# Two fewer opening dummy matmuls, other places for the rest, and another interleaving of two streams

**Profiler page.** The page is one execution under the profiler, slowest core; times in us unless marked ns, Lnnn a source line. Parts: engine busy times, 40 slices in busy tenths (PEclk is TensorE's granted clock), DMA queues, the critical chain, the costliest instruction groups (busy, mean ns, idle before and its releaser), DMA issues.

```text
span 245.8 us, 5733 instructions; the slowest of 8 cores (244.6 to 245.8 us)
## 1 busy us (share of the span) xinstructions
PE 226.7 (92%) x2161; PEld 174.2 (71%) x2161; DVE 162.6 (66%) x538; ACT 141.3 (57%) x402; POOL 39.3 (16%) x92
## 2 busy tenths in 40 slices
PE   7989879999999998799999999788899988999996
PEld 2457447789999995476678655456788765768995
DVE  4274797777855567986845456998498335666554
ACT  2445476477887764785865335756266555444431
POOL 3333400200000021002013231002243320120000
PEclk9999999999999999999999999999999999999999
DMA  6999999700000000940000000000000000000000
GB/s 129 272 331 340 326 301 325 245 3 0 3 1 4 0 3 0 328 187 3 3 4 0 3 0 0 0 3 0 4 0 3 0 3 0 0 3 3 0 3 21
DMA packets 3921, 17.52 MB, mean 71 GB/s; under 512 B 563, under 2 KB 1459, under 8 KB 3126
## 3 DMA queue, kind: packets, MB, share of 16 engines
q1 hardware_dynamic: 3894, 17.16, 22.0%
HBM read 17.02 MB, written 0.13 MB: 70 GB/s over the span
## 4 chain that ended last, share of the span: by engine, by line
PE 62%; DVE 19%; issue 9%; POOL 4%; ACT 4%; DVEq 0%; POOLq 0%; ACTq 0%
PE ps L932 9%; PE ps L958 8%; PE ps L959 8%; PE ps L546 4%; DVE smx L617 4%; PE ps L428 3%; POOL rstd L409 3%; PE ps L538 3%; DVE p L621 3%; PE ps L504 2%; PE ps L440 2%; PE ps L1877 2%; PE ps L1449 2%; PE ps L1170 1%; PE ps L1440 1%
## 5 line engine op out<-in xcount | busy, mean ns | idle before, releaser
L409 POOL TENSOR_TENSOR rstd<-mv,neghalf 128x1 f32<-128x1 f32 x34 | 18.7, 551 | 149.6 <-DVE mv L405 142.5
L958 PE MATMUL ps<-xnT,w_all 128*128 128x128 f32 x192 | 37.8, 279 | 0.0
L959 PE MATMUL ps<-xnT,w_all 128*128 128x128 f32 x192 | 37.1, 275 | 0.0
L998 ACT ACTIVATE sg<-ps,gate_half 128x128 f32<-128x128 f32 x64 | 24.2, 378 | 11.6 <-PE ps L959 9.3
L932 PE MATMUL ps<-w_all,hT 128*128 128x128 f32 x192 | 30.0, 277 | 0.7 <-DVE acc L1103 0.6
L958 PEld LDWEIGHTS ps<-xnT,w_all 128*128 128x128 f32 x192 | 29.2, 192 | 1.2 <-issue 0.4
L959 PEld LDWEIGHTS ps<-xnT,w_all 128*128 128x128 f32 x192 | 29.2, 192 | 0.0
L428 PE MATMUL ps<-zeros_bf 128*128 128x512 bf16 x83 | 27.0, 391 | 0.0
L932 PEld LDWEIGHTS ps<-w_all,hT 128*128 128x128 f32 x192 | 25.5, 192 | 1.3 <-DVE acc L1103 1.3
L1056 DVE SCALAR_TENSOR_TENSOR hT<-sg,val 128x128 f32<-128x128 f32 x64 | 17.2, 291 | 11.4 <-ACT val L999 11.1
L999 ACT ACTIVATE val<-ps,cols 128x128 f32<-128x128 f32 x64 | 24.2, 379 | 0.0
(11 more groups left out here) (307 smaller groups left out, 429.7 us busy)
## 6 DMA issues: line engine op xcount, KB each, us to landing
w_all<-in_w SPq DMA_DIRECT2D x4, 1536.0 KB, 17.9
w_all<-in_w SPq DMA_DIRECT2D x1, 3076.0 KB, 12.1
w_all<-in_w SPq DMA_DIRECT2D x1, 2048.0 KB, 30.8
w_all<-in_w SPq DMA_DIRECT2D x5, 256.0 KB, 23.9
w_all<-in_w SPq DMA_DIRECT2D x1, 768.0 KB, 27.8
w_all<-in_w SPq DMA_DIRECT2D x1, 512.0 KB, 7.0
wide_bias<-in_wide_bias SPq DMA_DIRECT2D x1, 384.0 KB, 7.9
wt<-in_qw SPq DMA_DIRECT2D x1, 384.0 KB, 23.9
```

What stands on the lines that cost most here:

```text
L409: nc.gpsimd.tensor_tensor(z.rstd, z.mv[:, 1:2], neghalf[:, :], ALU.pow).then_inc(z.sem["rstd"], 1)
L958: nc.tensor.matmul(gate_ps, m.weights(j, "gate"), z.xnT, start=True, stop=True)
L959: nc.tensor.matmul(value_ps, m.weights(j, "value"), z.xnT, start=True, stop=True).then_inc(z.sem["f_psum"], 1)
L998: nc.scalar.activation(z.sg[:, j % 2, :], gate_ps, ACT.Tanh, scale=0.5, bias=gate_half[:, e * 8 + 4 + b:e * 8 + 5 + b])
```

**Timings so far.**

| what | value |
| --- | --- |
| median time | 247.51 us |
| the profiled execution | 247.63 us, its span 245.8 us (cores 244.6 to 245.8) |
| TensorE busy | 226.7 us, 92% of the span |
| VectorE busy | 162.6 us, 66% |
| ScalarE busy | 141.3 us, 57% |
| GpSimd busy | 39.3 us, 16% |
| dummies in the slots (L428) | 83 |
| opening dummies (L1877) | 10 |
| chain that ended last, by engine | TensorE 62%, VectorE 19%, issue 9%, GpSimd 4%, ScalarE 4% |
| granted TensorE clock | 0.999 to 1.000 on every core |

**Task.**

```python
x = x + _L0_attn_ref(_layernorm(x), ...)    # sliding window attention, 16 heads, then a feed-forward
x = x + _L0_xattn_ref(_layernorm(x), ctx_1024, ctx_1024, mask, ...)
x = x + _L0_ffn_ref(_layernorm(x), ...)     # 8 experts, hidden 512, gated
x = x + _L1_attn_ref(_layernorm(x), ...)    # rotary attention
x = x + _L1_xattn_ref(_layernorm(x), ctx_1024, ...)
x = x + _L1_ffn_ref(_layernorm(x), ...)     # dequantised weights plus low rank
x = x + _L2_attn_ref(_layernorm(x), ...)    # attention of the top 25 queries of each head
x = x + _L2_xattn_ref(_layernorm(x), ctx_1024, ...)
x = x + _L2_ffn_ref(_layernorm(x), ...)
x = x + _L3_attn_ref(_layernorm(x), ...)    # linear attention
x = x + _L3_xattn_ref(ctx_1024, ctx_1024, _layernorm(x), ...)
x = x + _L3_ffn_ref(_layernorm(x), ...)     # 8 experts, top 2 of them weighted
```

**Change tried.** Three tables change; no function does. Opening dummies: 8 in place of 10. The slots: before, stream 0 had 35 ones and stream 1 had 48; after, 57 and 36. The five slots in front of the first turning held three dummies in stream 0 and two in stream 1, and hold none after; the two behind it held two and one, and hold one and one. The lists of turns keep their sums (859, 321, 405 and 71 steps), since the steps are the same, but are another interleaving all along; GpSimd and VectorE now begin with stream 1 (their list begins with 0), TensorE lets stream 0 take no step and stream 1 six at first.

```diff
-TURNS = [[0, 3, 1, 1, 5, 1, 1, 3, 3, 1, 6, 1, 2, 3, 1, 3, 4, 5, 1, 1, 5, 1, 1, 6, 4, 1, 4, 1, 2, 1, 6, 1, 2, 13, 1, 2, 8,
...
+TURNS = [[0, 6, 1, 1, 2, 1, 5, 2, 1, 6, 1, 1, 1, 3, 2, 1, 2, 1, 1, 5, 2, 1, 4, 3, 2, 5, 5, 4, 1, 4, 1, 1, 2, 1, 2, 1, 1,
...
-         [0, 1, 3, 1, 3, 4, 5, 5, 4, 3, 1, 1, 7, 8, 6, 1, 2, 1, 1, 1, 1, 3, 3, 2, 3, 2, 1, 2, 1, 1, 1, 1, 4, 4, 3, 1, 1,
...
+         [0, 2, 1, 1, 1, 3, 4, 5, 5, 4, 3, 1, 1, 6, 1, 1, 7, 6, 1, 2, 1, 2, 3, 1, 3, 3, 2, 2, 2, 2, 1, 1, 1, 3, 5, 1, 1,
...
-         [1, 1, 1, 1, 1, 1, 4, 1, 1, 2, 1, 2, 4, 1, 1, 2, 1, 1, 10, 1, 1, 10, 1, 1, 5, 2, 2, 1, 1, 1, 1, 1, 3, 1, 2, 1,
...
+         [0, 1, 1, 1, 1, 1, 1, 5, 6, 4, 3, 1, 1, 2, 1, 8, 1, 1, 10, 1, 1, 4, 2, 1, 2, 1, 1, 1, 1, 3, 1, 2, 1, 2, 1, 1, 2,
...
-         [1, 2, 3, 1, 5, 4, 3, 2, 3, 2, 1, 1, 4, 3, 1, 1, 1, 1, 2, 2, 1, 1, 2, 3, 6, 4, 1, 1, 1, 1, 1, 2, 1, 1, 1, 1]]
...
+         [0, 1, 1, 4, 4, 1, 1, 1, 4, 2, 1, 2, 2, 1, 4, 3, 1, 1, 2, 1, 1, 2, 1, 1, 2, 2, 2, 2, 1, 1, 1, 1, 1, 2, 4, 2, 1,
...
-HUMS = ['10011110000001110000100010100000000000000000010000000000000000000000100010000000000000000101000100000010000000000000000011000011101100000000000000000000000001010000000101000010000001000000001000000001101',
-        '10100100001000000110101001001110000000100100000100100000010100100000011110100000000000000000000000000000011000000100101100111000000000000000000000001000010000001100100001000010000000000010010010011010110']
-
-
-HUM_START = 10
+HUMS = ['00000100001000000011011001111010100010110000000100001011111100100000101001110000000000011100000000000000000001000110110111111000100000000001000000010100000000001100111000000100000000000000000100010110000',
+        '00000100000000100010010100000000000000000000001011001101001000000000010001000000000000000000000000000000000000000000001000000000011010000000000000001000001100001001000111001011001010000000000001100101010']
+
+
+HUM_START = 8
```

**Outcome.** Run time went down by 0.74%.

The changed kernel takes 245.21 us, the median of 14 runs, against 247.51 us before (also 14 runs, 247.41 to 247.65). By the medians that is 2.3 us faster, inside the forecast range and 0.9 us under the forecast of 246.1 us. The recorded ratio of the runs is 0.9926, 95% interval 0.9909 to 0.9943, which stands for a gain of 1.8 us (1.4 to 2.3), and the means of the runs, 245.64 against 247.53 us, differ by 1.9 us. The two readings differ because the 14 runs are of two kinds: ten lie between 244.47 and 245.47 us, and four between 246.89 and 247.42 us. In each of these four, one or two cores show a mean granted TensorE clock of 0.978 or 0.979 and a span of 245.0 to 245.6 us, where the cores at 0.999 or 1.000 have 242.1 to 243.3.

The account below looks back on a forecast made before the run. In the opening TensorE was taken to be held up by its own dummies. 247.5 - 2.0 (opening) + 1.1 (more slot dummies) - 0.5 (interleaving, a guess) = 246.1 us, range 244.2 to 248.2, with 0.63 for faster.

Parts of the forecast that it names:

- the opening: Kernel start: eight dummies let the transposes follow 2.5 us sooner; 0.5 us lost to a slow rate, so 2.0 us gained.
- sixteen more slot dummies: Slots behind the first turnings, 91 dummies for 75: sixteen more cost 3.4 us, a third on the chain, 1.1 us back.
- the interleaving: Order of the two streams' steps: a guessed gain of 0.5 us, since it sets how dummies and steps fill waits.
- The way to a slower time: First stream's scores and values: TensorE stays at the slow rate, work doubles, 249.5 us; any slower result had 0.23.

**Why the forecast of a gain held, and why its size was short by 0.9 us.**

The forecast was a gain of 1.4 us, made of 2.0 from the opening, minus 1.1 for sixteen more slot dummies, plus a guessed 0.5 for the interleaving. The main cause of the measured 2.3 us is double. The shorter opening gives 1.25 to 1.4 us: the kernel before with that part alone took 246.28 us against 247.62, and the changed kernel with it undone took 246.46 against 245.21. The new interleaving and the new places of the slot dummies together give 1.1 to 1.2 us, and only together. So the forecast had the opening right in kind and some 0.6 us too large, and put the other two terms together at a loss of 0.6 us where a gain of about 1.1 was measured. The two errors cancel in part; that the total came within 0.9 us is to that extent luck.

**The opening, forecast at 2.0 us: right in mechanism, too large.** TensorE had been held by its own dummies: its first transpose stood at 7.41 us with its input ready at 4.68. After, it starts at 4.69 us and the scores at 6.18, 2.55 us sooner than before. That an earlier start carries to the end is seen within one execution of the kernel before: its eight cores start the first scores at 7.41 to 8.73 us, and each has its end 237.1 to 237.2 us later. On core 3 the dummies' weight loads of 4.58 us and later already took 0.10 us, on core 1 still 0.15 us at 6.83, so core 3 reached its first transpose earlier (start us, duration us); core 3, then core 1:

```profile
4.58 0.10 PEld L1877 LDWEIGHTS ps<-zeros_bf 128*128 128x128 bf16 x1 [0.16 <-issue]
...
5.88 0.14 PEld L440 LDWEIGHTS ps<-consts,xn 128*128 128x128 f32 x1
```

```profile
6.83 0.15 PEld L428 LDWEIGHTS ps<-zeros_bf 128*128 128x128 bf16 x1 [0.28 <-issue]
7.12 0.14 PEld L440 LDWEIGHTS ps<-consts,xn 128*128 128x128 f32 x1
```

1.24 us at the transpose, and 1.2 us in the spans, 244.6 against 245.8. With the opening changed alone, the latest core started its first scores at 6.89 us, 1.84 us sooner than the latest before (8.73), so up to there the forecast 2.0 us was right within 0.2. What the term missed is that a dip of the clock can follow in mid-run. In the profiled execution of that kernel seven of eight cores were under 1.00, where the kernel before shows 0.999 to 1.000; the four at 0.986 needed 237.8 to 237.9 us from the first scores to the end in place of 237.1 to 237.2, and the longest of their spans is 244.6 us, where the latest starter, at full clock, has 244.0. In two of its four executions the slowest core was at full clock; they took 245.94 and 246.14 us, a gain of 1.6 us, and the other two 246.43 and 246.48. So of the 0.6 us and more that are missing in the median some 0.15 lie ahead of the first scores and about 0.25 went to the clock; the rest is open. The same 1.6 us stand between the changed kernel with the opening undone (246.46 us) and those six executions of the changed kernel in which no core was under 0.999 (mean 244.9). The Trainium skill ("TensorE: Matmul & The Clock Gate", "What's actually happening") says that the window of the monitor behind that clock is free-running and does not start with the kernel; the cores of one execution of the kernel before agree, as the rate rose before 4.6 us on one and after 6.8 us on another.

**The slot dummies, forecast as a cost of 1.1 us: wrong in sign.** The step took the dummies' share of the chain (3.3%) as their price, and a part of it was misread: the five in front of the first turning are 1.83 us of the chain, 0.37 us each and not 0.445, which changes the term by little. The chain, followed back from the last instruction through what released each step, counts a dummy that stands last, also one that stands in a wait which would have been there without it. All 91 taken out of the changed kernel make it 260.6 us, 15.4 us slower; 75 at the old places make it 256.08. Without them the price runs through the granted clock: 0.881 to 0.919, against 0.993 to 1.000 with them. Up to 149 us their absence cost nothing on a core that was read; from there to 195 us it cost 5.0 us, at a clock of 0.50 to 0.51 from 149 to 165 us, and by the end 10.6 us, at a clock of 0.80 from 200 us on. What the sixteen more are worth by themselves, at places made for the new order, was not tried.

**The interleaving, forecast as a gain of 0.5 us by itself: wrong, as it has no value of its own.** With no slots filled the new order is 5.8 us slower than the old (260.6 against 254.81), and with the old slots 9.8 us slower (256.08 against 246.28). The old order with the new slots is 11.6 us slower than with its own (257.87 against 246.28), and no faster than with none (254.81). The clock is not all of that: three cores at a clock of 1.000 still had spans of 250.3 to 250.6 us, against 244.0 on a core at 1.000 with the order's own slots, so some of the dummies stand where they delay ready work. The fault of the sum was to add a term for slots and a term for order. A slot's place is given in the stream's own steps, so a new order puts each dummy in front of other work: in the old order the new slots put 12 dummies into the stretch from 84 to 100 us, where its own put 4 (and in the new order the new ones put 14 there), and the later stream then ended layer 1 at 154.9 us in place of 149.0. Which of the dummies do the harm was not tried.

**Where the matched pair wins its 1.1 us** is read from the writes of the residual x (line, tiles, count, durations, start of the first and of the last), between two kernels with the same opening on cores at full clock. First the old order and slots (core 3, span 244.0), then the changed kernel (core 5, span 242.8):

```profile
L1265 DVE TENSOR_TENSOR x<-xs,ps x2: 279/284/289, 142.5 to 149.0; 128x128 f32<-128x128 f32 x2
L1570 DVE SCALAR_TENSOR_TENSOR x<-ps,gate,xs x2: 351/352/352, 189.2 to 196.7; 128x128 f32<-128x128 f32 x2
L1103 DVE SCALAR_TENSOR_TENSOR x<-ps,gates,acc x4: 350/350/352, 83.5 to 241.6; 128x128 f32<-128x128 f32 x4
```

```profile
L1267 DVE TENSOR_TENSOR x<-xs,ps x2: 286/288/289, 143.8 to 149.6; 128x128 f32<-128x128 f32 x2
L1572 DVE SCALAR_TENSOR_TENSOR x<-ps,gate,xs x2: 351/352/352, 191.5 to 194.9; 128x128 f32<-128x128 f32 x2
L1105 DVE SCALAR_TENSOR_TENSOR x<-ps,gates,acc x4: 350/351/351, 88.8 to 240.5; 128x128 f32<-128x128 f32 x4
```

The later stream ends layer 1 at 149.0 and 149.6 us, so the new order is 0.6 us behind; it ends the cross attention of layer 2 at 196.7 and 194.9; and it ends all at 241.6 and 240.5. The later stream's stretch from 149 to 197 us became 2.4 us shorter, and 1.3 us were given back around it. The earlier stream's became longer: from 142.5 to 189.2 us it took 46.7 us, from 143.8 to 191.5 it takes 47.7. So the new order gives time of the stream that is ahead to the one that is behind, and the two end this block 3.4 us apart in place of 7.5. Of the 1.1 us at the end, 0.3 lie ahead of the first scores of these two cores (6.89 and 6.58 us); behind the first scores the pair wins 0.8 us, on every core at full clock (236.2 to 236.3 us from there to the end, in place of 237.1 to 237.2). In the middle of the stretch, from 160 to 180 us, TensorE is busy 18.91 us where it was 17.05 with the old order and the same opening. That its waits there are filled with the other stream's matmuls is the likely reading, but matmuls were not counted by stream; and which of the four engines' lists does it was not tried.

**The way to a slower time, a slow rate through the first scores and values (249.5 us), did not happen.** In the changed kernel the second stream's transposes at 5.54 us ran at the fast rate on its slowest core. On the core where the scores came latest they still took 0.42 us each at 5.82 us and later, the scores started at 6.81 us, and the first eight took 1.18 us, against 1.14 before.

**What to carry to other kernels.**

Opening dummies are worth only what they overlap: stop them where the first real operand is ready, and a microsecond won there is found one to one in the spans of the cores that keep the full clock. Dummies inside a woven order are no cost to be priced by their share of the chain; here they fitted one order, and the other order needed other places (a mismatch cost 11.6 and 10.9 us, the matched pair won 1.1). Look at the granted clock by core after any shift, also one that only removes work: it can uncover a dip elsewhere that takes back a part.

**What the runs showed of the hardware that was not expected.**

- The granted clock fell without any long wait. Without slot dummies it fell at about 149 us; from 139 to 149 us TensorE's longest wait for another engine was 0.6 us, and it was busy 2.66 us of the last 4. From 149 to 165 us the clock stood at 0.50 to 0.51 while the records show TensorE busy 15.13 of 16 us (5.67 + 4.46 + 5.00). A high busy share in a stretch is therefore no sign that its clock was full; part of it is the lower clock itself, as each matmul takes longer.
- Stretches in which TensorE was equally busy were followed by a fall of the clock in one execution and by none in another. On core 0, TensorE is busy 2.64 us of the 4 us from 154 to 158 in the kernel before and of those from 152 to 156 with the opening changed alone; the clock stays at 1.00 in the first and falls in the second (columns as in the section on the profile after: stretch, length, busy us and count of PE, PEld, DVE, ACT, POOL, granted clock, DMA share, GB/s). First before, then with the opening changed alone:

```profile
154.00:156.00 2.00, 1.33 (x13) 0.59 (x12) 2.00 (x6) 1.60 (x4) 0.00 (x0) 1.00 0.00 0
156.00:158.00 2.00, 1.31 (x11) 0.86 (x11) 1.97 (x8) 1.99 (x5) 0.00 (x0) 1.00 0.00 0
158.00:160.00 2.00, 2.00 (x11) 0.80 (x12) 1.91 (x8) 1.42 (x4) 0.00 (x0) 1.00 0.00 0
```

```profile
152.00:154.00 2.00, 1.33 (x15) 0.98 (x16) 2.00 (x6) 1.21 (x4) 0.00 (x0) 1.00 0.00 0
154.00:156.00 2.00, 1.31 (x9) 0.48 (x6) 1.97 (x6) 1.99 (x4) 0.00 (x0) 1.00 0.00 0
156.00:158.00 2.00, 2.00 (x10) 1.33 (x11) 2.00 (x7) 1.59 (x5) 0.00 (x0) 0.52 0.00 0
```

- The moment when the rate rises in the opening differs between the cores of one execution by over 2 us, and the slowest core sets the metric. With ten opening dummies the spans of the eight cores lay between 244.6 and 245.8 us. The profile's granted clock reads 1.00 throughout the opening all the same; there the rate is read from durations (0.15 and then 0.10 us for the dummies' weight loads).
- Moving the first scores 0.5 to 2.3 us earlier, by core, with the same order and the same later dummies, brought a mean granted clock of 0.986 to 0.993 on seven of eight cores of the profiled execution (on the one shown the dip lies near 156 us), and on two to four in its other three, where the kernel before shows 0.999 to 1.000 on all eight. In the profiled execution of the changed kernel one core of eight has such a dip, and four of its 14 executions have a deeper one (0.978 or 0.979), which costs about 2 us:

```profile
core 3: 243.2 us, clock 0.993
core 4: 242.3 us, clock 1.000
```
